# Attention loop: where the narrow score products stand on TensorE

## The chip, the cores and the metric
One Trainium2 chip, eight cores, one program on each: core 2r + h computes half h of batch row r, and no core waits for another. The metric is the device time of the slowest core in microseconds, median over runs. The engines are TensorE (PE, with its weight loads PEld), VectorE (DVE), ScalarE (ACT), GpSimd (POOL) and the DMA queues (SP).

## The reference
One transformer layer on x of 4 x 512 x 128, in float32; the attention part is what the change touches.
```
q, k, v = x @ W + b, as 16 heads of 8 channels
scores = q k^T / sqrt(8), causal mask, softmax over the keys
x = layernorm(x + (attn v) @ Wo + bo)
x_mixed = three-tap mix of x over neighbouring tokens
h = x_mixed @ W1[p] + b1[p];  y_p = h @ W2[p] + b2[p]   for 9 paths p
idx = argmax(tanh(x_mixed @ Wo1 + bo1) @ Wo2 + bo2)      one path per token
x = layernorm(layernorm(x + y_idx) * gamma + beta)
```

## The kernel before
Each core owns two segments of 128 queries, and holds all 512 keys of its row as four slots of 128: BEFORE, FIRST, SECOND, AFTER. The 16 heads are worked on as 8 pairs. The rows of q and k of a pair (`q_rows`, `k_rows`) lie on 128 partitions, the first head on 0 to 63 (called L here), the second on 64 to 127 (H). A score product of one head is therefore a TensorE product over 64 rows, `head_rows(s)`.

The scores are made twice. Once as queries x keys, so that VectorE can take each query's maximum over the keys: `second` (two PSUM banks, one for each head, 512 keys) and `first_b` (one bank, 256 keys of each head). GpSimd splits the negated maxima into three bf16 parts (`split_max`, four operations), TensorE turns these with `shift_rows` into `spare`, and VectorE adds them to the rows of q (`add_shift`). Then the scores are made again as keys x queries with the maximum already in them: `wide` (two banks, three slots of keys) and `narrow` (one bank, slot BEFORE, 256 columns of each head). ScalarE takes the exponential of each (`exp_wide`, `exp_narrow`) into `probs`. Causal masks are added by full-row products with the identity `identb`. After two pairs, `weigh_wide` and `weigh_narrow` multiply four heads' probabilities with v (32 products), and `turn_out` turns the result back.

Nothing is scheduled: every engine's order is written out by hand in one loop of ten steps. In step t, TensorE makes the maximum's scores of pair t and the exponential's scores of pair p = t - 2, and the shift product of pair t - 1. The first and second weighing stand in steps 5 and 7, `turn_out` in 6 and 8, the products of the halo queries (two extra queries a core, `halo_weigh`) in step 2, and the last two weighings behind the loop. Steps 8 and 9 have no maximum's scores.

Every engine waits on counting semaphores. Those that matter here: `wide_filled` and `narrow_filled` let ScalarE begin; `wide_probs` and `narrow_probs` (`s_wide`, `s_narrow`) tell TensorE that a bank was read; `shift_rows_ready` (`s_shift`) that the rows of q are shifted; `first_filled` and `first_reduced` stand for `first_b`; `first_filled_of_first_head` and `s_narrow_half` keep a bank's two halves apart, as both write into one bank.

Of the kernel before, what the change touches and what calls it, by code (L numbers as in the profile page):

```python
# [17 lines left out]
SEG = 128  # L18
HALF = 2 * SEG
SLOTS = T // SEG  # L20
BEFORE, FIRST, SECOND, AFTER = range(SLOTS)
NSEG = 2
NQ = NSEG * SEG + 2
OWNQ = NSEG * SEG
Q0 = SEG - 1
SEG_COL = [1, 1 + SEG]
PAIRS = H // 2
# [27 lines left out]
def program(nc, xw, wqb, wv_in, early, rows_in, halo_in, bv, x_own, x_halo, wo_in, bo, mixg, w1_in, b1_in, w2_in, b2_in,  # L55
            wg1_in, bg1_in, wg2_in, bg2_in, gamma, beta, edge_in, out):
    ctx = ExitStack()
    with ctx:
# [3 lines left out]
        def sem(name):  # L62
            return ctx.enter_context(nc.semaphore(name))
# [17 lines left out]
        ident, identb = sb("ident", [128, 128]), sb("identb", [128, 128], BF16)  # L81
        mask_qk, mask_kq = sb("mask_qk", [128, SEG], BF16), sb("mask_kq", [128, SEG], BF16)
# [7 lines left out]
        k_rows, q_rows = sb("k_rows", [128, PAIRS, T], BF16), sb("q_rows", [128, PAIRS, OWNQ], BF16)  # L90
# [32 lines left out]
        wide, narrow, second, first_b = banks("wide", 2), banks("narrow"), banks("second", 2), banks("first_b")  # L123
# [27 lines left out]
        s_second_mm, s_first_mm, s_smax, s_fmax = sem("second_filled"), sem("first_filled"), sem("second_reduced"), sem("first_reduced")  # L151
        s_qhalo, s_hmm, s_hmax, s_hbias, s_hexp = sem("q_halo_ready"), sem("halo_scores"), sem("halo_max"), sem("halo_bias"), sem("halo_probs")
        s_hT_mm, s_hT, s_hout_mm, s_hsel, s_hind = sem("halo_turned"), sem("halo_turned_taken"), sem("halo_weighed"), sem("halo_own_taken"), sem("halo_indicator")
        s_first_half, s_narrow_half = sem("first_filled_of_first_head"), sem("narrow_filled_of_first_head")
        s_parts, s_shift_mm, s_shift = sem("max_parts_ready"), sem("shift_rows_product"), sem("shift_rows_ready")
        s_wide_mm, s_narrow_mm, s_wide, s_narrow = sem("wide_filled"), sem("narrow_filled"), sem("wide_probs"), sem("narrow_probs")
        s_pv, s_o, s_oT, s_norm = sem("attention_out"), sem("attention_out_taken"), sem("attention_out_turned"), sem("attention_normalised")
# [15 lines left out]
        def head_rows(s):  # L173
            return slice(s * HROWS, (s + 1) * HROWS)
# [5 lines left out]
        def keys(slot):  # L180
            return slice(slot * SEG, (slot + 1) * SEG)
# [457 lines left out]
        def _(pe):  # L639
# [13 lines left out]
            for slot in range(SLOTS):  # L653
                mm = pe.matmul(v_bank[:, keys(slot)], xT_wk[:, keys(slot)], wv[:, :], start=True, stop=True)
# [81 lines left out]
            def max_first(pair, s):  # L736

                if s:
                    pe.wait_ge(s_first_half, pair + 1)
                elif pair == 0:  # L740
                    pe.wait_ge(s_v_raw, 1)
                else:
                    pe.wait_ge(s_fmax, pair)
                r, at = head_rows(s), s * 2 * SEG
                mm = pe.matmul(first_b[:, 0, at:at + 2 * SEG], q_rows[r, pair, seg(0)], k_rows[r, pair, 0:2 * SEG],  # L745
                               start=not s, stop=False, skip_group_check=True)
                if s:
                    both = first_b[:, 0, :].rearrange("r (s c) -> r s c", s=2)[:, :, SEG:]
                    mm = pe.matmul(both, identb[:, :], mask_qk[:, :].unsqueeze(1).broadcast_to([128, 2, SEG]), start=False, stop=True,  # L749
                                   skip_group_check=True)  # L750
                mm.then_inc(s_first_mm if s else s_first_half, 1)

            def shift_rows(pair):

# [7 lines left out]
                                   start=True, stop=True)  # L762
                mm.then_inc(s_shift_mm, 1)

            def wide_fill(pair):

                if pair:
                    pe.wait_ge(s_wide, pair)
                else:
                    pe.wait_ge(s_ksel, SEL_PAIRS - 1)  # L770
                    pe.wait_ge(s_qsel, SEL_PAIRS - 1)
                pe.wait_ge(s_shift, pair + 1)
                for s in range(2):
                    r = head_rows(s)
                    pe.matmul(wide[:, s, 0:OWNQ], k_rows[r, pair, keys(FIRST)], q_rows[r, pair, :], start=True, stop=False)  # L775
                for slot, at in ((SECOND, OWNQ), (AFTER, OWNQ + SEG)):
                    for s in range(2):
                        r = head_rows(s)
                        pe.matmul(wide[:, s, at:at + SEG], k_rows[r, pair, keys(slot)], q_rows[r, pair, seg(1)],  # L779
                                  start=False, stop=False)  # L780
                for s in range(2):
                    causal = wide[:, s, :].rearrange("r (n c) -> r n c", n=2)[:, :, 0:SEG]
                    mm = pe.matmul(causal, identb[:, :], mask_kq[:, :].unsqueeze(1).broadcast_to([128, 2, SEG]), start=False, stop=True)  # L783
                mm.then_inc(s_wide_mm, 1)

            def narrow_fill(pair, s):

                if s:
                    pe.wait_ge(s_narrow_half, pair + 1)
                elif pair:  # L790
                    pe.wait_ge(s_narrow, pair)
                r, at = head_rows(s), s * OWNQ
                mm = pe.matmul(narrow[:, 0, at:at + OWNQ], k_rows[r, pair, keys(BEFORE)], q_rows[r, pair, :], start=True, stop=True)  # L793
                mm.then_inc(s_narrow_mm if s else s_narrow_half, 1)

            def weigh(heads, slots, dst):

# [68 lines left out]
            for step in range(STEPS):  # L866
                p = step - 2
                if step < PAIRS:
                    max_second(step)
                    max_first(step, 0)  # L870
                if 0 <= p < PAIRS:
                    wide_fill(p)
                if step < PAIRS:
                    max_first(step, 1)
                if 0 <= p < PAIRS:
                    narrow_fill(p, 0)
                if 0 <= step - 1 < PAIRS:
                    shift_rows(step - 1)
                if 0 <= p < PAIRS:
                    narrow_fill(p, 1)  # L880
                if step == 0:
                    halo_scores()
                if step == 1:
                    for pair in range(3, SEL_PAIRS):
                        select(pair)
                if step == 1:
                    halo_turn()
                if step == 2:
                    halo_weigh()
                if step in (5, 7):  # L890
                    weigh_wide((step - 5) // 2)
                    weigh_narrow((step - 5) // 2)
                if step in (6, 8):
                    turn_out((step - 6) // 2)
                if step == 8:
                    pe.wait_ge(s_smax, PAIRS)
                    pe.wait_ge(s_hind, 1)
                    pe.matmul(side_bank[:, 0:2], hout[:, :, :].rearrange("r h d -> r (h d)"), hind[:, :], start=True, stop=True).then_inc(s_ha_mm, 1)
# [15 lines left out]
            for n in range(NSEG):  # L914
                mm = pe.transpose(attnT_bank[:, SEG_COL[n]:SEG_COL[n] + SEG], attn[:, n, :], ident[:, :])
# [43 lines left out]
            for g in range(G3):  # L959
                r = GW + (NP if g == G3 - 1 else 0)  # L960
                pe.wait_ge(s_m, g + 1)
                for n in range(NSEG):
                    mm = pe.matmul(y_banks[n][:, 0:D], hid_sel[0:r, g, n * SEG:(n + 1) * SEG], w2[0:r, g, :],
                                   start=False, stop=g == G3 - 1)
# [103 lines left out]
```

## Time and profile before
| | |
|---|---|
| median of 3 runs | 66.04 us (65.97 to 66.21) |
| the profiled execution's own time | 66.2 us |
| its span, slowest core (core 5) | 64.6 us |
| spans of the eight cores | 63.8 to 64.6 us |
| busy: TensorE, VectorE, ScalarE, GpSimd | 53.3, 38.7, 26.0, 22.6 us |

The span runs from the first to the last instruction of the slowest core; the time adds what lies around it. The attention loop with its ten steps fills about 11.7 to 40.4 us of the span, the weighings behind it go to about 43.2, and the output product, the norms and the second part of the layer fill the rest. In rows of the timeline, a row with x2 or x32 merges instructions of one line that follow each other: its start is that of the first, its length reaches to the end of the last. A matmul's length is a model and holds the time in which its result drains; what a product costs the engine is read from one start to the next.

### The profile page before, as it was taken

To read this page: it belongs to the slowest core of one execution; us is meant where nothing else is said; L and a number is where in the kernel's file an instruction comes from. 1 tells how busy PE (TensorE), PEld (TensorE's weight loads), DVE (VectorE), ACT (ScalarE), POOL (GpSimd) and SP (SyncE) were. 2 spreads that over 40 slices of the span, in tenths; PEclk is the share of its full clock that TensorE was granted. 3 is DMA by queue.
4 is the path that set the end of the run, shared out by engine and by line. 5 is a ranking of instruction groups with operands and counts; after the bars stand their busy time and mean duration, and the time that the engine had idled before them with its cause. 6 is when DMAs were issued, how large, how long until landed. Compare 5 with 4: busy or idle time off the path is not lost.

```text
span 64.6 us, 1621 instructions; the slowest of 8 cores (63.8 to 64.6 us)
## 1 busy us (share of the span) xinstructions
PE 53.3 (82%) x440; PEld 29.3 (45%) x440; DVE 38.7 (60%) x106; ACT 26.0 (40%) x44; POOL 22.6 (35%) x78
## 2 busy tenths in 40 slices
PE   3989999998999989999999999998889669680000
PEld 1337844323546435545554645855545138470000
DVE  1988798288948398991689622006464624547830
ACT  0795651900739083754475486640200034300000
POOL 3964678205051304225022264576333100004030
PEclk9999999999999999999999999999999999999855
DMA  0592085256434224520000000000000000000002
GB/s 0 91 262 48 25 264 164 56 115 123 115 81 139 55 42 33 168 72 10 0 0 0 0 0 0 10 0 0 0 0 5 0 0 10 0 0 5 0 0 81
DMA packets 5005, 3.19 MB, mean 49 GB/s; under 512 B 1465, under 2 KB 4772, under 8 KB 4996
## 3 DMA queue, kind: packets, MB, share of 16 engines
q1 hardware_dynamic: 4244, 2.69, 17.0%
q10 hardware_dynamic: 752, 0.39, 2.6%
q8 instruction: 4, 0.07, 0.5%
q14 instruction: 5, 0.04, 0.3%
HBM read 1.97 MB, written 0.92 MB: 45 GB/s over the span
## 4 chain that ended last, share of the span: by engine, by line
PE 73%; DVE 8%; issue 6%; DMA 5%; ACT 1%; POOL 1%; DVEq 1%; ACTq 0%; POOLq 0%
PE first_b L745 5%; PE narrow L793 5%; DMA xT_wk<-in_xw 5%; PE out_b L802 5%; PE wide L783 4%; PE second L731 4%; PE spare L761 3%; PE second L733 3%; PE first_b L749 3%; PE spare L832 2%; PE first_b L802 2%; PE second L802 2%; PE wide L668 2%; PE second L649 2%; PE wide L779 2%
## 5 line engine op out<-in xcount | busy, mean ns | idle before, releaser
L505 DVE TENSOR_REDUCE nmax<-second 128x2 f32<-128x1024 f32 x8 | 9.8, 1224 | 6.1 <-PE second L733 4.4
L418 ACT ACTIVATE probs<-wide 128x1024 f32<-128x1024 f32 x8 | 8.2, 1025 | 7.7 <-PE wide L783 7.7
L315 POOL TENSOR_SCALAR nparts<-nmax 128x4 bf16<-128x4 f32 x8 | 1.7, 208 | 15.3 <-DVE nmax L509 15.3
L354 POOL TENSOR_TENSOR rstd<-mv,minus_half 128x2 f32<-128x2 f32 x3 | 2.1, 700 | 11.3 <-DVE mv L567 11.3
L509 DVE TENSOR_REDUCE nmax<-first_b 128x2 f32<-128x512 f32 x8 | 5.4, 681 | 0.0
L425 ACT ACTIVATE probs<-narrow 128x512 f32<-128x512 f32 x8 | 4.8, 597 | 0.2
L745 PE MATMUL first_b<-k_rows,q_rows 64*128 64x256 bf16 x16 | 4.4, 278 | 0.3
L793 PE MATMUL narrow<-q_rows,k_rows 64*128 64x256 bf16 x16 | 4.5, 279 | 0.1
L514 DVE TENSOR_TENSOR q_rows<-spare,q_rows 128x256 bf16<-128x256 f32 x8 | 3.3, 414 | 1.8 <-PE spare L761 1.8
L832 PE MATMUL spare<-ks,identb 128*128 128x512 bf16 x16 | 4.3, 380 | 0.0
L644 PE MATMUL spare<-const-bfloat16-1.0 128*128 128x512 bf16 x7 | 3.1, 624 | 1.1 <-PEq L1053 1.1
L731 PE MATMUL second<-k_rows,q_rows 64*128 64x512 bf16 x16 | 3.1, 385 | 0.3 <-issue 0.3
L783 PE MATMUL wide<-mask_kq,identb 128*128 128x256 bf16 x16 | 3.1, 278 | 0.0
L802 PE MATMUL out_b<-probs,v 128*32 128x256 f32 (+1 forms) x64 | 3.0, 328 | 0.1
L451 ACT ACTIVATE gate<-second,bg 32x128 f32<-32x128 f32 x1 | 0.4, 358 | 6.4 <-PE second L937 6.4
L473 DVE COPY select_w<-identb 128x48 bf16<-128x48 bf16 (+2 forms) x24 | 2.7, 217 | 0.2 <-DVE identb L477 0.2
L775 PE MATMUL wide<-q_rows,k_rows 64*128 64x256 bf16 x16 | 2.8, 274 | 0.0
L520 DVE RECIPROCAL rden<-first_b 128x8 f32<-128x8 f32 x1 | 0.2, 208 | 4.2 <-PE first_b L826 4.2
L779 PE MATMUL wide<-q_rows,k_rows 64*128 64x128 bf16 x32 | 2.7, 216 | 0.0
L745 PEld LDWEIGHTS first_b<-k_rows,q_rows 64*128 64x128 bf16 x16 | 1.5, 92 | 2.7 <-issue 1.9
L793 PEld LDWEIGHTS narrow<-q_rows,k_rows 64*128 64x128 bf16 x16 | 1.5, 93 | 2.2 <-issue 0.7
L761 PE MATMUL spare<-identb,nparts 128*128 128x128 bf16 x16 | 2.3, 222 | 0.2
(200 smaller groups left out, 117.2 us busy)
## 6 DMA issues: line engine op xcount, KB each, us to landing
k_scratch<-ks SPq DMA_DIRECT2D x3, 128.0 KB, 1.9
k_rows<-k_scratch SPq DMA_DIRECT2D x12, 32.0 KB
w<-in_w SPq DMA_DIRECT2D x2, 144.0 KB
xT_wk<-in_xw SPq DMA_DIRECT2D x1, 192.0 KB, 3.3
q_scratch<-qs SPq DMA_DIRECT2D x1, 192.0 KB, 2.2
q_rows<-q_scratch SPq DMA_DIRECT2D x2, 96.0 KB
xT_wk<-in_xw SPq DMA_DIRECT2D x1, 128.0 KB, 3.4
q_scratch<-qs SPq DMA_DIRECT2D x1, 128.0 KB, 1.9
```

The source lines that it names most:

```text
L418: act.activation(probs[:, h:h + 2, 0:512], wide[:, :, :], ACT.Exp, scale=scale).then_inc(s_wide, 1)
L425: act.activation(probs[:, h:h + 2, 512:768], narrow[:, 0, :].rearrange("r (s c) -> r s c", s=2), ACT.Exp, scale=scale).then_inc(s_narrow, 1)
L505: dve.tensor_reduce(nmax[:, pair % 2, 1, :], second[:, :, :], AX.X, ALU.max, negate=True).then_inc(s_smax, 1)
L509: dve.tensor_reduce(nmax[:, pair % 2, 0, :], first_b[:, 0, :].rearrange("r (s c) -> r s c", s=2), AX.X, ALU.max, negate=True).then_inc(s_f ...
L731: pe.matmul(second[:, s, :], q_rows[r, pair, seg(1)], k_rows[r, pair, :], start=True, stop=False)
L745: mm = pe.matmul(first_b[:, 0, at:at + 2 * SEG], q_rows[r, pair, seg(0)], k_rows[r, pair, 0:2 * SEG], start=not s, stop=False, skip_group_ ...
L761: mm = pe.matmul(shift_bank[:, seg(n)], nparts[:, pair % 2, n].rearrange("r s t -> r (s t)"), identb[:, :], start=True, stop=True)
L779: pe.matmul(wide[:, s, at:at + SEG], k_rows[r, pair, keys(slot)], q_rows[r, pair, seg(1)], start=False, stop=False)
L783: mm = pe.matmul(causal, identb[:, :], mask_kq[:, :].unsqueeze(1).broadcast_to([128, 2, SEG]), start=False, stop=True)
L793: mm = pe.matmul(narrow[:, 0, at:at + OWNQ], k_rows[r, pair, keys(BEFORE)], q_rows[r, pair, :], start=True, stop=True)
L802: mm = pe.matmul(dst[32 * i:32 * i + 32, cols], v[:, slot, h, :], probs[:, h % 8, at:at + cols.stop - cols.start], start=slot == FIRST, st ...
L832: pe.matmul(dst, identb[:, :], ks[:, 0, :], start=True, stop=True)
```

## The change
Two things move on TensorE, and nothing on the other engines. The narrow product of the second head (H) goes ahead of the wide products, behind the first half (L) of `first_b`; that of the first head (L) goes behind the second half (H) of `first_b`. For that, the mask product of `first_b` becomes a function of its own and comes behind the second narrow product, with the shift product behind it. The wait on `s_narrow` belongs to whichever narrow product is issued first, so it now stands ahead of the wide products, and `s_narrow_half` counts the second head's product.

```diff
             def max_first(pair, s):
...
-                if s:
-                    both = first_b[:, 0, :].rearrange("r (s c) -> r s c", s=2)[:, :, SEG:]
-                    mm = pe.matmul(both, identb[:, :], mask_qk[:, :].unsqueeze(1).broadcast_to([128, 2, SEG]), start=False, stop=True,
-                                   skip_group_check=True)
-                mm.then_inc(s_first_mm if s else s_first_half, 1)
+                if not s:
+                    mm.then_inc(s_first_half, 1)
+
+            def mask_first():
+
+                both = first_b[:, 0, :].rearrange("r (s c) -> r s c", s=2)[:, :, SEG:]
+                pe.matmul(both, identb[:, :], mask_qk[:, :].unsqueeze(1).broadcast_to([128, 2, SEG]), start=False, stop=True,
+                          skip_group_check=True).then_inc(s_first_mm, 1)
...
             def narrow_fill(pair, s):
 
-                if s:
+                if not s:
                     pe.wait_ge(s_narrow_half, pair + 1)
                 elif pair:
                     pe.wait_ge(s_narrow, pair)
                 r, at = head_rows(s), s * OWNQ
                 mm = pe.matmul(narrow[:, 0, at:at + OWNQ], k_rows[r, pair, keys(BEFORE)], q_rows[r, pair, :], start=True, stop=True)
-                mm.then_inc(s_narrow_mm if s else s_narrow_half, 1)
+                mm.then_inc(s_narrow_half if s else s_narrow_mm, 1)
...
             def wide_fill(pair):
...
                 pe.wait_ge(s_shift, pair + 1)
+                narrow_fill(pair, 1)
                 for s in range(2):
...
                 if step < PAIRS:
                     max_first(step, 1)
                 if 0 <= p < PAIRS:
                     narrow_fill(p, 0)
+                if step < PAIRS:
+                    mask_first()
                 if 0 <= step - 1 < PAIRS:
                     shift_rows(step - 1)
-                if 0 <= p < PAIRS:
-                    narrow_fill(p, 1)
```

TensorE's products in step 3 of the loop, before, from the first half of `first_b` to the last narrow product (the names behind "waits" are semaphores; a half product shows its columns, and its rows are those of one head):
```order
L745 MATMUL first_b<-k_rows,q_rows 128x256 [waits first_reduced]
L775 MATMUL wide<-q_rows,k_rows 128x256 [waits wide_probs,shift_rows_ready]
L775 MATMUL wide<-q_rows,k_rows 128x256
L779 MATMUL wide<-q_rows,k_rows 128x128 x4
L783 MATMUL wide<-mask_kq,identb 128x2x128 x2
L745 MATMUL first_b<-k_rows,q_rows 128x256 [waits first_filled_of_first_head]
L749 MATMUL first_b<-mask_qk,identb 128x2x128
L793 MATMUL narrow<-q_rows,k_rows 128x256 [waits narrow_probs]
L761 MATMUL spare<-identb,nparts 128x128 [waits max_parts_ready,shift_rows_ready]
L761 MATMUL spare<-identb,nparts 128x128
L793 MATMUL narrow<-q_rows,k_rows 128x256 [waits narrow_filled_of_first_head]
```
The same step of TensorE after the change:
```order
L745 MATMUL first_b<-k_rows,q_rows 128x256 [waits first_reduced]
L775 MATMUL narrow<-q_rows,k_rows 128x256 [waits wide_probs,shift_rows_ready,narrow_probs]
L789 MATMUL wide<-q_rows,k_rows 128x256 x2
L793 MATMUL wide<-q_rows,k_rows 128x128 x4
L797 MATMUL wide<-mask_kq,identb 128x2x128 x2
L745 MATMUL first_b<-k_rows,q_rows 128x256 [waits first_filled_of_first_head]
L775 MATMUL narrow<-q_rows,k_rows 128x256 [waits narrow_filled_of_second_head]
L753 MATMUL first_b<-mask_qk,identb 128x2x128
L764 MATMUL spare<-identb,nparts 128x128 [waits max_parts_ready,shift_rows_ready]
L764 MATMUL spare<-identb,nparts 128x128
```
One narrow product and its wait on `narrow_probs` moved ahead of the wide products, the other from behind the mask to ahead of it, and mask and shift product became neighbours. Steps 2 to 7 all have this form; in step 2 the narrow product has no `narrow_probs` to wait for.

TensorE at the end of the loop, step 9 and the start of the third weighing, before:
```order
L775 MATMUL wide<-q_rows,k_rows 128x256 [waits wide_probs,shift_rows_ready]
L775 MATMUL wide<-q_rows,k_rows 128x256
L779 MATMUL wide<-q_rows,k_rows 128x128 x4
L783 MATMUL wide<-mask_kq,identb 128x2x128 x2
L793 MATMUL narrow<-q_rows,k_rows 128x256 [waits narrow_probs]
L793 MATMUL narrow<-q_rows,k_rows 128x256 [waits narrow_filled_of_first_head]
L802 MATMUL first_b<-probs,v 32x256 [waits first_reduced,wide_probs]
```
and after:
```order
L775 MATMUL narrow<-q_rows,k_rows 128x256 [waits wide_probs,shift_rows_ready,narrow_probs]
L789 MATMUL wide<-q_rows,k_rows 128x256 x2
L793 MATMUL wide<-q_rows,k_rows 128x128 x4
L797 MATMUL wide<-mask_kq,identb 128x2x128 x2
L775 MATMUL narrow<-q_rows,k_rows 128x256 [waits narrow_filled_of_second_head]
L806 MATMUL first_b<-probs,v 32x256 [waits first_reduced,wide_probs]
```
Here no product of `first_b` is left to stand beside: in steps 8 and 9 the first narrow product, with its wait, heads the step, and the second stands alone behind the wide masks.

## Rows read from the trace of the kernel before
**Rows 1.** The page: the chain that ended last, and the granted clock in 40 slices
```profile
PEclk9999999999999999999999999999999999999855
...
PE 73%; DVE 8%; issue 6%; DMA 5%; ACT 1%; POOL 1%; DVEq 1%; ACTq 0%; POOLq 0%
```
**Rows 2.** Timeline of TensorE, step 2: start us, length us, engine, line, operation
```profile
17.87 0.39 PE L731 MATMUL second<-k_rows,q_rows 64*128 64x512 bf16 x2
...
18.41 0.28 PE L745 MATMUL first_b<-k_rows,q_rows 64*128 64x256 bf16 x1
18.42 0.38 PE L775 MATMUL wide<-q_rows,k_rows 64*128 64x256 bf16 x2
...
18.84 0.39 PE L783 MATMUL wide<-mask_kq,identb 128*128 128x256 bf16 x2
19.17 0.28 PE L745 MATMUL first_b<-k_rows,q_rows 64*128 64x256 bf16 x1
19.38 0.28 PE L749 MATMUL first_b<-mask_qk,identb 128*128 128x256 bf16 x1
19.59 0.28 PE L793 MATMUL narrow<-q_rows,k_rows 64*128 64x256 bf16 x1
19.81 0.28 PE L761 MATMUL spare<-identb,nparts 128*128 128x128 bf16 x2
20.02 0.28 PE L793 MATMUL narrow<-q_rows,k_rows 64*128 64x256 bf16 x1
20.25 1.16 PE L709 MATMUL out_b<-v,hprobT 128*32 128x144 f32 x8
21.35 0.39 PE L731 MATMUL second<-k_rows,q_rows 64*128 64x512 bf16 x2
```
**Rows 3.** Timeline of ScalarE, steps 2 and 5; in brackets idle before, and releaser
```profile
19.33 1.02 ACT L418 ACTIVATE probs<-wide 128x1024 f32<-128x1024 f32 x1 [1.02 <-PE wide L783]
...
28.27 1.02 ACT L418 ACTIVATE probs<-wide 128x1024 f32<-128x1024 f32 x1 [1.10 <-PE wide L783]
...
29.19 0.59 ACT L425 ACTIVATE probs<-narrow 128x512 f32<-128x512 f32 x1
```
**Rows 4.** Timeline, steps 2, 4 and 5: VectorE, GpSimd, and what TensorE starts behind them
```profile
19.79 0.68 DVE L509 TENSOR_REDUCE nmax<-first_b 128x2 f32<-128x512 f32 x1
...
24.83 1.22 DVE L505 TENSOR_REDUCE nmax<-second 128x2 f32<-128x1024 f32 x1 [0.27 <-PE second L733]
...
25.97 0.68 DVE L509 TENSOR_REDUCE nmax<-first_b 128x2 f32<-128x512 f32 x1
...
26.57 0.41 DVE L514 TENSOR_TENSOR q_rows<-spare,q_rows 128x256 bf16<-128x256 f32 x1
...
27.12 0.28 PE L775 MATMUL wide<-q_rows,k_rows 64*128 64x256 bf16 x2
...
27.94 0.22 POOL L318 TENSOR_TENSOR nparts<-nmax_rest,nparts 128x4 bf16<-128x4 f32 x1
...
28.42 0.28 PE L761 MATMUL spare<-identb,nparts 128*128 128x128 bf16 x2
```
**Rows 5.** Timeline, marks of steps 5 to 9 on TensorE and VectorE
```profile
29.01 1.51 PE L802 MATMUL out_b<-probs,v 128*32 128x256 f32 x32
...
30.45 0.39 PE L731 MATMUL second<-k_rows,q_rows 64*128 64x512 bf16 x2
...
32.98 0.41 DVE L514 TENSOR_TENSOR q_rows<-spare,q_rows 128x256 bf16<-128x256 f32 x1
...
34.42 1.22 DVE L505 TENSOR_REDUCE nmax<-second 128x2 f32<-128x1024 f32 x1
...
37.02 0.28 PE L775 MATMUL wide<-q_rows,k_rows 64*128 64x256 bf16 x2
...
38.00 0.27 PE L761 MATMUL spare<-identb,nparts 128*128 128x128 bf16 x2
...
39.11 0.28 PE L775 MATMUL wide<-q_rows,k_rows 64*128 64x256 bf16 x2
...
40.42 1.51 PE L802 MATMUL first_b<-probs,v 128*32 128x256 f32 x32
```

More of the change, by code:

```diff
@@ L153, in program @@
         s_hT_mm, s_hT, s_hout_mm, s_hsel, s_hind = sem("halo_turned"), sem("halo_turned_taken"), sem("halo_weighed"), sem("halo_own_taken"), sem("halo_indicator")
-        s_first_half, s_narrow_half = sem("first_filled_of_first_head"), sem("narrow_filled_of_first_head")
+        s_first_half, s_narrow_half = sem("first_filled_of_first_head"), sem("narrow_filled_of_second_head")
         s_parts, s_shift_mm, s_shift = sem("max_parts_ready"), sem("shift_rows_product"), sem("shift_rows_ready")
@@ L763, in shift_rows, with narrow_fill @@
                 mm.then_inc(s_shift_mm, 1)
+            def narrow_fill(pair, s):
+                if not s:
+                    pe.wait_ge(s_narrow_half, pair + 1)
+                elif pair:
+                    pe.wait_ge(s_narrow, pair)
+                r, at = head_rows(s), s * OWNQ
+                mm = pe.matmul(narrow[:, 0, at:at + OWNQ], k_rows[r, pair, keys(BEFORE)], q_rows[r, pair, :], start=True, stop=True)
+                mm.then_inc(s_narrow_half if s else s_narrow_mm, 1)
             def wide_fill(pair):
@@ L784, in wide_fill @@
                 mm.then_inc(s_wide_mm, 1)
-            def narrow_fill(pair, s):
-                if s:
[L789 to L793, printed above, removed]
-                mm.then_inc(s_narrow_mm if s else s_narrow_half, 1)
             def weigh(heads, slots, dst):
```

## The prediction
> **What bounds the kernel now.** I read the page first. The chain that ended last is TensorE for 73% of the span, and the granted clock stands at 9 tenths or more until the last three slices [rows 1]: the attention loop runs at the 2.4 GHz level. Then the timeline, TensorE alone, of one step [rows 2]. The reader is to see a packing rule in the start times. Two opposite-half products of 256 columns cost one: first_b (0-63) starts at 18.41, wide at 18.42, and all of first_b, wide and its four later products are over by 18.84. Two full-row products of 256 columns take 18.84 to 19.17 = 0.33. So 256 columns stream in about 0.11 us, and each change between half-row and full-row products costs about 0.11 more. A lone product of 256 columns between changes therefore takes a slot of 0.21 to 0.22: first half b, its mask, narrow, shift product and narrow stand at 19.17, 19.38, 19.59, 19.81, 20.02. That is what the two narrow products cost now: two slots, 0.43 a step.
>
> But TensorE is not alone. ScalarE's exponential of wide starts 0.49 after the wide masks (18.84 to 19.33); the exponential of narrow follows it by 0.92 at the least (28.27 to 29.19) and takes about 0.60 (0.59 in its row) [rows 3]. VectorE's three operations follow each other 1.14 and 0.60 apart (24.83, 25.97, 26.57), the max of first starts 0.41 after first_b's mask (19.38 to 19.79), and TensorE's wide products wait for VectorE's shift add: 26.57 plus 0.41, and 0.14 later, at 27.12, they start; 0.55 in all. GpSimd's four operations end at 28.16 and the shift product starts at 28.42, which is 2.45 after the max that they split (25.97) [rows 4]. These are the rings that can take over.
>
> **The change part by part.** Arithmetic, VectorE, ScalarE, GpSimd and both DMA queues keep their programs; only TensorE's order and one semaphore's sense change. Narrow(second head, H for rows 64-127) is issued behind first_b's first half (rows 0-63, L), narrow(L) behind first_b's second half (H), in another PSUM bank each time. First_b's mask then comes after narrow(L), with the shift product right behind it.
>
> Beside first_b, an opposite-half narrow costs nothing if it overlaps: in L first_b and wide already stand one behind the other while H is idle. Beyond overlap, mask and shift product are now both full-row, so one change between them goes: 0.11. From the second half of first_b to what follows the last narrow, before: 19.17 to 20.25 = 1.08. After: 0.21 (pair) + 0.11 (mask) + 0.23 (shift) = 0.55. A step limited by TensorE alone gains 0.53.
>
> The price from both sides: an overlap costs between 0 and 0.11 (the full columns). I take 0.01, as between 18.41 and 18.42. The shift behind the mask costs 0.11 to 0.21; I take 0.11, as two full-row products do at 18.84. The Trainium skill, TensorE: Matmul & The Clock Gate (Measured speedup vs the span model), gives four row-packed products of 32 rows a speedup of 3.07, not 4; as an estimate a packed pair of 256 columns would then take 0.03 us more, and two pairs in each of eight steps at most 0.5 us more, so 65.6. The trace speaks against it for two halves: from second's pair of 512 columns to first_b, 17.87 to 18.41, is 0.54, which is just 0.21 for the pair, 0.11 for two masks of 128 and 0.11 for each of two changes, with no room for the 0.06 that the pair would take more [rows 2].
>
> The new wait is the point of the change that the sum turns on. Before, narrow(L) waited for the previous pair's narrow exponential, and stood behind the wide masks. Now narrow(H) has this wait, **ahead of the wide products**. Queued behind it on TensorE: wide, its masks, first_b's second half, its mask, the shift product. For them wait ScalarE, VectorE and GpSimd. The ring is: wide masks +0.49 exponential of wide, +0.92 exponential of narrow, +0.60 its end, +0.14 to TensorE (as from VectorE [rows 4]), +0.43 narrow(H) and wide to the masks (with narrow(H) late it no longer lies beside first_b, so H streams three times 256 columns plus a change) = 2.58 a step. Before, the masks' path from this wait did not exist. Steps of TensorE alone would now take 1.84, so this ring binds wherever no weighing hides it.
>
> Now the loop, in the page's times, from step 2.
> Step 2 (pair 0 has nothing to wait for): masks 18.84, shift at 19.49, halo product at 19.72 instead of 20.25; step 3 starts at 21.35 − 0.53 = 20.82.
> Step 3: masks 0.97 into the step (18.84 − 17.87), 21.79. Max of first: mask at 20.82 + 1.51, +0.41 = 22.74; shift add 23.34; wide may start at 23.89. Narrow exponential ends 21.79 + 0.49 + 0.92 + 0.60 = 23.80; narrow(H) of step 4 starts at 23.94. The two rings are nearly level.
> Step 4: masks 24.37, max of first 24.37 + 0.33 + 0.21 + 0.41 = 25.32. Step 5: masks 24.37 + 2.58 = 26.95; second half 27.28, mask 27.49; the shift product waits for GpSimd, 25.32 + 2.45 = 27.77. Weighing starts 0.37 later (28.42 to 29.01 is 0.59, of which 0.22 is narrow's slot), at 28.14 instead of 29.01: 0.87 won, 0.53 of it in step 2 and none between the masks of steps 3 and 5.
> Step 6 starts at 30.45 − 0.87 = 29.58 [rows 5]. Masks 30.55, all ScalarE work long done; narrow(H) of step 7 starts 2.15 later (0.49 + 0.92 + 0.60 + 0.14) at 32.70, its masks 33.13. Max of first 29.58 + 1.51 + 0.41 = 31.50, shift add 32.10, next max of second 1.44 later (32.98 to 34.42) 33.54, max of first 34.68.
> Step 7: shift product at 31.50 + 2.45 = 33.95, weighing 34.32, over 1.44 later (29.01 to 30.45) at 35.76. The shift add ends its part at 34.68 + 0.60 + 0.55 = 35.83: wide of step 8 starts there instead of 37.02. Masks 36.26.
> Step 8: shift product 34.68 + 2.45 = 37.13 (38.00 before), TensorE ready 37.13 + 1.11 − 0.21 = 38.03 (38.00 to 39.11, less the narrow slot); but the narrow exponential lets narrow(H) start only at 36.26 + 2.15 = 38.41. Masks 38.84, narrow(L) 39.17, third weighing 0.23 later at 39.40 instead of 40.42.
> The loop gives 1.02 us. Behind it the last two weighings, the output product and both norms follow with their lengths unchanged, and the program before step 2 is the same. Profiled execution 66.2 − 1.02 = 65.2; the runs' median is 0.16 below that execution, so 65.0. I say **65.1**.
>
> **The rivals.**
> (a) *The halves do not overlap* in the new pairs. For: none of the rows has first_b and narrow side by side. Against: first_b and wide. The narrow slots then cost their columns: 0.11 at first_b's second half in each step, 0.11 more at narrow(H) where it isn't late. The same walk gives steps 3 at 21.03, the first weighing about 28.6, the third 40.05: 0.37 won, 65.7 to 65.8.
> (b) *The narrow exponential does not bind*, because narrow(H) finds it done. Then VectorE's shift add binds at almost the same times (23.89 for 23.94, 32.65 for 32.70), and only step 8 gets 38.05 for 38.41: 64.7.
> (c) *Slower: the new ring is longer than counted.* Once, at 28.27, the wide exponential started 0.82 behind its masks (27.12 + 0.33), not 0.49 [rows 3, 4]; and narrow can follow wide by its full 1.02. Such a lateness, 0.33 and 0.10, was harmless while nothing stood behind narrow's wait. Put into the ring at steps 3, 4, 6 or 7 and 8 it costs up to four times 0.43 = 1.7, and the kernel goes to 66.8. It decides from 1.02 / 4 = 0.26 a ring. Against it: it shows in one step of eight, under a weighing that would still hide it.
> (d) *The change does nothing to the time*, if the loop is really paced by VectorE. Its own spacing is 1.14 + 0.60 + 0.41 = 2.15 a step; the step from 26.57 (shift add) to the next max of second behind the weighing, which can't come before 30.45, is far longer, and even at 24.83 it had waited 0.27 for TensorE [rows 4, 5]. Only between weighings could it be so, and there the walk above already counts it.
>
> **How the numbers follow.** The forecast 0.55; (a) 0.10; (b) 0.10; (c) 0.12; (d) 0.02; and 0.11 for mixtures, with one late exponential or one slot kept, 65.4 to 66.3, near no change. A measurement of this kernel tells about 0.5% (0.33 us), so faster ends at 65.7. Faster: forecast, (b), a third of (a) and half the mixtures, 0.74. Same: 0.14. Slower: 0.12. The range goes from (b) with a little less, 64.6, to 66.0, which takes in (a) and most mixtures; (c) is left out.
>
> **What would show it.** Right: narrow starts within 0.02 of first_b or of wide, and fewer than 0.25 us between first_b's second half and its mask; in steps 4, 5, 7, 8 and 9 TensorE idle ahead of the first narrow, released by ScalarE; the first weighing near 28.1, the third near 39.4; from the wide masks of step 4 to those of step 5, and from step 8's to step 9's, about 2.58. Wrong: a mask of first_b 0.3 or more behind its second half (a); no idle time before narrow (b); exponentials of wide starting over 0.6 behind their masks in several steps (c).

## The result, and the profile after

Over 20 executions each, the changed kernel against the kernel before stands at a ratio of **0.9864, 95% interval 0.9835 to 0.9893**: 1.4% less, or 0.9 us of 66.2. The ratio compares only each kernel's undisturbed executions, those within 1.5% of its fastest, and of the changed kernel's 20 these are four. Over all 20 the medians are 66.25 us after and 66.19 us before, and why these two are so near is half of what this study found. The changed kernel's executions fall into two heaps: of 32 in all (20, and 12 more in a later comparison), 10 took 65.04 to 65.64 us and 22 took 66.02 to 67.32. The executions of before lie at 65.89 to 66.42 in the first comparison, with one at 67.69. In the later one the medians of all executions are 65.77 after and 66.11 before: six of 12 were in the lower heap there.

The mechanism first, on a core that kept its clock. Core 0 of the changed kernel spans 63.0 us. TensorE in step 2, from the start of the step to the next; it answers to [rows 2]:

```profile
17.17 0.39 PE L731 MATMUL second<-k_rows,q_rows 64*128 64x512 bf16 x2
...
17.71 0.28 PE L745 MATMUL first_b<-k_rows,q_rows 64*128 64x256 bf16 x1
17.71 0.28 PE L775 MATMUL narrow<-q_rows,k_rows 64*128 64x256 bf16 x1
...
18.14 0.39 PE L797 MATMUL wide<-mask_kq,identb 128*128 128x256 bf16 x2
18.47 0.28 PE L745 MATMUL first_b<-k_rows,q_rows 64*128 64x256 bf16 x1
18.47 0.28 PE L775 MATMUL narrow<-q_rows,k_rows 64*128 64x256 bf16 x1
18.68 0.28 PE L753 MATMUL first_b<-mask_qk,identb 128*128 128x256 bf16 x1
18.80 0.28 PE L764 MATMUL spare<-identb,nparts 128*128 128x128 bf16 x2
19.01 1.18 PE L709 MATMUL out_b<-v,hprobT 128*32 128x144 f32 x8
20.12 0.39 PE L731 MATMUL second<-k_rows,q_rows 64*128 64x512 bf16 x2
```

The reader is to see two pairs with one start each, 17.71 and 18.47; from first_b to the wide masks 0.43 as before, with a narrow product more in it; 0.21 from the second pair to the mask; 0.12 from the mask to the shift product. The step takes 2.95 instead of 3.48.

Between weighings the new wait is there. Timeline of core 0, steps 3 to 5 and the start of the first weighing, what answers to [rows 3] and [rows 4]; the brackets give idle time ahead and what ended it:

```profile
21.59 1.02 ACT L418 ACTIVATE probs<-wide 128x1024 f32<-128x1024 f32 x1 [1.45 <-PE wide L797]
22.51 0.59 ACT L425 ACTIVATE probs<-narrow 128x512 f32<-128x512 f32 x1
22.65 0.41 DVE L514 TENSOR_TENSOR q_rows<-spare,q_rows 128x256 bf16<-128x256 f32 x1
...
23.31 0.27 PE L775 MATMUL narrow<-q_rows,k_rows 64*128 64x256 bf16 x1 [0.17 <-ACT probs L425]
...
23.73 0.39 PE L797 MATMUL wide<-mask_kq,identb 128*128 128x256 bf16 x2
24.22 1.02 ACT L418 ACTIVATE probs<-wide 128x1024 f32<-128x1024 f32 x1 [1.12 <-PE wide L797]
25.14 0.59 ACT L425 ACTIVATE probs<-narrow 128x512 f32<-128x512 f32 x1
25.93 0.27 PE L775 MATMUL narrow<-q_rows,k_rows 64*128 64x256 bf16 x1 [0.17 <-ACT probs L425]
26.35 0.39 PE L797 MATMUL wide<-mask_kq,identb 128*128 128x256 bf16 x2
27.45 0.81 PE L806 MATMUL out_b<-probs,v 128*32 128x256 f32 x13
```

This is the ring, once round: masks 23.73, exponential of wide 24.22 (+0.49), of narrow 25.14 (+0.92), narrow product 25.93 (+0.79), masks 26.35 (+0.42): 2.62 us. The marks of steps 8 and 9 on the same core, and the third weighing, which answer to [rows 5]:

```profile
35.26 0.27 PE L775 MATMUL narrow<-q_rows,k_rows 64*128 64x256 bf16 x1 [0.18 <-issue]
...
37.82 0.27 PE L775 MATMUL narrow<-q_rows,k_rows 64*128 64x256 bf16 x1 [0.54 <-ACT probs L425]
...
38.24 0.39 PE L797 MATMUL wide<-mask_kq,identb 128*128 128x256 bf16 x2
38.57 0.28 PE L775 MATMUL narrow<-q_rows,k_rows 64*128 64x256 bf16 x1
```

The third weighing begins at 38.78, 21.61 us behind the start of step 2 at 17.17; before it was 40.42 - 17.87 = 22.55. I call this stretch **the loop** below. It gave 0.94 us, and what follows it is as long as it was (63.0 - 38.78 = 24.2, before 64.6 - 40.42 = 24.2).

Now the other heap. The page is that of core 7, the slowest, 64.4 us of span in an execution of 66.07 us; its chain and its clock answer to [rows 1]:

```profile
PEclk9999999999999999999999985699999999999975
...
PE 62%; DVE 11%; issue 10%; POOL 8%; ACT 2%; DVEq 1%; POOLq 0%; ACTq 0%
```

Three slices in the middle stand at 5 to 8 tenths. By the microsecond on core 7 (length; busy time and count of TensorE, weight loads, VectorE, ScalarE, GpSimd; granted clock; DMA):

```profile
37.00:38.00 1.00, 0.46 (x8) 0.35 (x8) 0.40 (x3) 0.50 (x2) 0.49 (x5) 1.00 0.00 0
38.00:39.00 1.00, 1.00 (x11) 0.31 (x11) 0.00 (x0) 0.23 (x1) 0.44 (x5) 0.55 0.06 16
39.00:40.00 1.00, 1.00 (x14) 0.52 (x17) 0.00 (x0) 1.00 (x3) 0.50 (x4) 0.50 0.00 0
40.00:41.00 1.00, 1.00 (x21) 0.78 (x16) 0.00 (x0) 0.34 (x1) 0.86 (x2) 0.50 0.00 0
41.00:42.00 1.00, 1.00 (x20) 0.52 (x16) 0.00 (x0) 0.19 (x1) 0.58 (x3) 0.75 0.00 0
```

The granted clock is 1.00 until 38, with TensorE busy 0.46 of the last microsecond, the one in which it waits 0.54 us for the exponential; then it is 0.50, the 1.2 GHz level, for a little over three. The end of step 9 and the third weighing lie in these:

```profile
38.93 2.75 PE L806 MATMUL first_b<-probs,v 128*32 128x256 f32 x32
```

2.75 us, where 1.51 is usual: 1.24 us more. Step 9 is longer too: core 7 began step 2 at 16.98, so its loop is 21.95 instead of 21.61, 0.34 more. Together that is 1.58, and core 2, which began step 2 at 17.00 and kept its clock, spans 62.8 for core 7's 64.4. Core 0 had the same 0.54 us of waiting and kept its clock. So the change gives 0.9 us on every core, and on some cores of most executions takes 1.6 back; as the slowest core is the time, one of eight is enough. Not all of the upper heap is of this kind: in three of its 22 executions (67.32, 66.87 and 66.49) the slowest core has 65.7, 65.2 and 64.8 us at a mean clock of 0.970, 0.966 and 0.964, a hold-up that the kernel before has too and that is met again below.

### The profile page after: what moved, and what is told of

The parts are those of the page before. It is cut to its first block, busy times and chain, and to the rows that moved or that the text cites. A ratio compares the mean times of both kernels' runs of the same rounds, so it can differ in the third digit from the quotient of the medians.

```text
span 64.4 us, 1621 instructions; the slowest of 8 cores (62.8 to 64.4 us)
## 1 busy us (share of the span) xinstructions
PE 51.6 (80%) x440; PEld 28.3 (44%) x440; DVE 37.5 (58%) x106; ACT 25.1 (39%) x44; POOL 22.9 (36%) x78
## 4 chain that ended last, share of the span: by engine, by line
PE 62%; DVE 11%; issue 10%; POOL 8%; ACT 2%; DVEq 1%; POOLq 0%; ACTq 0%
PE first_b L745 5%; PE out_b L806 5%; PE first_b L806 4%; PE wide L797 4%; PE second L731 4%; PE narrow L775 3%; PE second L733 2%; PE first_b L753 2%; PE spare L836 2%; POOL select_w L279 2%; PE second L806 2%; DVE nmax L505 2%; PE out_b L709 2%; PE wide L668 2%; DVE xmix L584 2%
## 5 line engine op out<-in xcount | busy, mean ns | idle before, releaser
L806 PE MATMUL first_b<-probs,v 128*32 128x256 f32 (+1 forms) x32 | 2.7, 523 | 0.0
```

The costliest lines, as they stand in the source:

```text
L806: mm = pe.matmul(dst[32 * i:32 * i + 32, cols], v[:, slot, h, :], probs[:, h % 8, at:at + cols.stop - cols.start], start=slot == FIRST, st ...
```

## The experiments

The loop of each kernel is measured on a core that kept its clock; the runs' ratio is to the kernel before on the same chip. Cores are counted as fallen when their mean granted clock over the whole span is under 0.94. That bound misses many: core 7 above stands at 0.955, and so do some cores that never fell in the loop, as the clock is low in the last slices of every core. The last column therefore counts the executions with a core at 0.957 or less that is also at least 1.0 us longer than the kernel's median core (than the core that kept its clock, where the exponential is done twice); in the changed kernel these are 31 cores of 256. The cores of the kernel before were recorded in 47 executions, not in the 20 of the first comparison.

| kernel | loop, us | ratio, interval | executions | cores under 0.94 | executions with a long core |
|---|---|---|---|---|---|
| before | 22.55 | | 47 | 0 of 376 | 0 |
| changed | 21.61 | 0.9864 (0.9835 to 0.9893); 0.9867 (0.9839 to 0.9894) | 32 | 15 of 256 | 20 |
| narrow(L) pair alone | 21.87 | 0.9972 (0.9926 to 1.0017) | 12 | 8 of 96 | 6 |
| narrow(H) pair alone | 22.00 | 0.9915 (0.9889 to 0.9941) | 4 | 1 of 32 | 1 |
| same halves side by side | 22.34 | 0.9964 (0.9926 to 1.0003) | 10 | 10 of 80 | 7 |
| narrow(H) behind wide | 21.27 | 0.9839 (0.9797 to 0.9880); 0.9799 (0.9766 to 0.9832) | 12 | 0 of 96 | 0 |
| changed, step 8 filled | 21.61 | 0.9902 (0.9871 to 0.9933) | 6 | 0 of 48 | 0 |
| behind wide, step 8 filled | 21.53 | 0.9874 (0.9835 to 0.9912) | 6 | 0 of 48 | 0 |
| changed, exponential twice | 23.11 | none; 71.0 to 71.5 us | 3 | 12 of 24 | 3 |
| before, exponential twice | 22.76 | none; 68.2 us | 1 | 1 of 8 | 1 |

**Do the halves overlap?** The halves were exchanged, so that each narrow product stands beside a product over the same rows:

```diff
                 pe.wait_ge(s_shift, pair + 1)
-                narrow_fill(pair, 1)
+                narrow_fill(pair, 0)
...
                 if 0 <= p < PAIRS:
-                    narrow_fill(p, 0)
+                    narrow_fill(p, 1)
```
(with the waits and counts of `narrow_fill` exchanged to match)

> The changed kernel with the halves exchanged: the narrow product of the first head beside first_b's first half (both rows 0 to 63), that of the second head beside the second half (both rows 64 to 127). Order of kinds, changes between half-row and full-row products and waits stay; only the overlap is taken away. Theory: the overlap of opposite halves is worth the columns, 0.11 us at each pair: first_b's second half to its mask 0.32 instead of 0.21, first_b to the wide masks 0.54 instead of 0.43 where nothing waits; from step 2 to the third weighing 22.2 us instead of 21.6 (22.55 before), 65.7. Rival: the gain is the spared change between products of half and full rows and the merged place, not the overlap; then the trace shows 0.21 and 0.43 as in the changed kernel, and 65.1.

Step 2 of this kernel on core 0, from first_b to the mask:

```profile
18.07 0.28 PE L745 MATMUL first_b<-k_rows,q_rows 64*128 64x256 bf16 x1
18.09 0.28 PE L789 MATMUL wide<-q_rows,k_rows 64*128 64x256 bf16 x1
18.20 0.27 PE L775 MATMUL narrow<-q_rows,k_rows 64*128 64x256 bf16 x1
...
18.62 0.39 PE L797 MATMUL wide<-mask_kq,identb 128*128 128x256 bf16 x2
18.94 0.28 PE L745 MATMUL first_b<-k_rows,q_rows 64*128 64x256 bf16 x1
19.06 0.27 PE L775 MATMUL narrow<-q_rows,k_rows 64*128 64x256 bf16 x1
19.26 0.28 PE L753 MATMUL first_b<-mask_qk,identb 128*128 128x256 bf16 x1
```

0.55 instead of 0.43 to the wide masks, 0.32 instead of 0.21 to the mask, narrow 0.12 to 0.13 behind first_b instead of with it. The theory's numbers are these, and the loop is 22.34 where 22.2 was expected. So the overlap is real and worth 22.34 - 21.61 = 0.73 us of the loop's 0.94; what the spared change of kind and the place give without it is 0.21. By the executions this kernel is no gain: the ratio rests on two of ten (65.76 and 65.94), and the median of all ten is 66.99 against 66.11 before. Its trace has the changed kernel's wait in step 8, too:

```profile
38.92 0.27 PE L775 MATMUL narrow<-q_rows,k_rows 64*128 64x256 bf16 x1 [0.54 <-ACT probs L425]
```

**Which pair gives what?** The first kernel has only narrow(L) beside first_b's second half, the other only narrow(H) beside its first half. The first, against the kernel before:

```diff
                 if 0 <= p < PAIRS:
                     narrow_fill(p, 0)
+                if step < PAIRS:
+                    mask_first()
                 if 0 <= step - 1 < PAIRS:
                     shift_rows(step - 1)
```

> One part of the change alone: the narrow product of the first head beside first_b's second half, the mask behind it; the narrow product of the second head stays behind the shift product, and no wait for the narrow exponential stands ahead of wide. Theory: a step that TensorE alone paces gains 0.32 (one slot of 0.21 and one change of 0.11) instead of 0.53, but the ring through the narrow exponential is gone; walking the steps with the same rows gives the first weighing at 28.35 (29.01 before) and the third at 39.76 (40.42 before): 0.66 won, 65.4, ratio 0.990, and no clock falls, because TensorE never waits long in step 8. Rival: the whole gain comes from the pair beside first_b's first half; then within 0.2 us of before.

Its loop, 17.85 to 39.72, is 21.87: 0.68 won, where 0.66 was expected. Two clauses missed. Its clock does fall, on 8 cores of 96. And the time of 65.4 at a ratio of 0.990 was not reached: the interval, 0.9926 to 1.0017, ends above it. Two of the seven executions that the ratio counts (66.49 and 66.56) have a fallen core; the five without take 65.71 to 65.98, where eight of the kernel before on this chip took 66.04 to 66.40. So the loop's rows show 0.68 won and the executions about 0.4; what takes the rest isn't known. Nor was TensorE without a wait in step 8; here the shift product waits for GpSimd:

```profile
37.31 0.27 PE L764 MATMUL spare<-identb,nparts 128*128 128x128 bf16 x2 [0.35 <-POOL nparts L318]
```

The other part, against the changed kernel:

```diff
-                if 0 <= p < PAIRS:
-                    narrow_fill(p, 0)
                 if step < PAIRS:
                     mask_first()
+                if 0 <= p < PAIRS:
+                    narrow_fill(p, 0)
```

> The other part of the change alone: the narrow product of the second head ahead of the wide products, beside first_b's first half, with its wait; that of the first head back behind first_b's mask. Theory: a step that TensorE paces gains one slot, 0.21 to 0.22, and the ring through the narrow exponential is there as in the full change; walking the steps gives 28.61 for the first weighing and 39.95 for the third (29.01 and 40.42 before): loop 22.08 us, 0.47 won, 65.6 in runs without a fallen clock; clocks fall as in the full change, since TensorE waits in step 8 as long. Rival: the wait costs more than the pair gives, so the time is that of before or more.

Loop 22.00 (17.60 to 39.60): 0.55 won, 0.47 expected. In step 2, which TensorE paces, the parts add up: it takes 3.17 with narrow(L)'s pair, 3.27 with narrow(H)'s and 2.95 with both, for 3.48 before. Over the loop the two sum to 1.23 and together give 0.94. The likely reason is the ring through the narrow exponential, which has TensorE wait 0.17 us in steps 4 and 5 once both are in; it was not taken apart step by step.

**Is the ring through the narrow exponential real?** It is done twice, once into a spare tile, in the changed kernel and in the one before:

```diff
                 act.wait_ge(s_narrow_mm, pair + 1)
+                act.activation(junk_narrow[:, :], narrow[:, 0, :], ACT.Exp, scale=scale)
```

> The changed kernel with the narrow exponential done twice on ScalarE (the first time into a spare tile), 0.55 to 0.6 us more before it releases TensorE. Theory of the ring through the narrow exponential: it binds between weighings, at steps 4 and 5 (0.55 each), 7 (about 0.4) and 8 to 9 (0.6 to 0.75): the loop from step 2 to the third weighing takes 23.8 us instead of 21.6. Rival: VectorE's and GpSimd's ring binds and ScalarE has slack; then under 0.5 us more.

> The kernel before the change, with the narrow exponential done twice as in the run on the changed kernel, where each second exponential came 0.48 us behind the first and the loop from step 2 to the third weighing took 1.50 us more (23.11 for 21.61 on the core that kept its clock). Theory: before the change nothing but a narrow product waits for this exponential, and late in the step, so it has slack: the loop takes at most 0.4 us more than 22.55, TensorE never waits for it over 0.2 us, and no core's clock falls. Rival: ScalarE's own load is what costs, wherever the wait stands; then 1.5 us more here too.

Changed kernel, core 4 (the one that kept its clock), steps 8 and 9:

```profile
38.05 0.59 ACT L426 ACTIVATE junk_narrow<-narrow 128x512 f32<-128x512 f32 x1
...
38.52 0.60 ACT L427 ACTIVATE probs<-narrow 128x512 f32<-128x512 f32 x1
39.27 0.27 PE L777 MATMUL narrow<-q_rows,k_rows 64*128 64x256 bf16 x1 [1.28 <-ACT probs L427]
...
40.22 1.51 PE L808 MATMUL first_b<-probs,v 128*32 128x256 f32 x32
```

TensorE's wait grows from 0.54 to 1.28. The loop grows by 1.50, from 21.61 to 23.11. Against the start of step 2 the first narrow product comes later by 0.52 in step 4, by 0.96 in step 5, by 1.14 in step 7, by 1.02 in step 8 and by 1.51 in step 9: four rings of 0.42 to 0.52, about what the second exponential adds behind the first (38.05 to 38.52), less what slack under the weighings gives back. I had reckoned 0.55 to 0.6 each, 2.2 in all. The same edit on the kernel before costs 0.21 (22.55 to 22.76). ScalarE's load is the same in both, so it is the wait's place that makes the difference. But the claim that no clock would fall in the kernel before missed: with the exponential doubled, core 7 of it fell at about 41 us, though TensorE's longest wait for the narrow exponential there was 0.15 us.

On seven cores of the changed kernel with the doubled exponential the clock fell, on two of them (cores 0 and 7) twice, and the spans went up to 69.4 us:

```profile
core 0: 68.8 us, clock 0.889
core 1: 66.1 us, clock 0.953
...
core 4: 64.4 us, clock 0.957
...
core 6: 67.6 us, clock 0.915
core 7: 69.4 us, clock 0.893
```

More waiting of TensorE, more falls: 5.9% of cores under 0.94 in the changed kernel, half of them here. Nor do they all stand behind step 8: on cores 0 and 7 the clock first fell at 26.4 and 27.3 us, behind the waits of 0.60 us in steps 4 and 5.

**Does filled idle time keep the clock?** Two products of 512 columns go where TensorE waits in step 8:

```diff
                     pe.matmul(side_bank[:, 0:2], ...).then_inc(s_ha_mm, 1)
+                    keep_clock(2, second[:, 0])
```

> The changed kernel with two idle-time products of 512 columns in step 8, behind the halo product, into the second's bank that nothing reads then; everything else as changed. On one core of the changed kernel's trace the granted clock stands at 0.50 from 38 to 41 us, right behind 0.54 us of TensorE waiting for the narrow exponential, and its third weighing takes 2.75 us instead of 1.51. Theory: that wait, which the change made, is what lets the clock fall on one core or another; with the wait filled no core's clock falls in the loop, all cores span 62.8 to 63.6 us, and the time is 65.1 (ratio to the kernel before 0.984) in every run. Rival: the clock falls for another reason (the denser products of the loop, or chance); then one core or more still spans over 64 us in most runs, and their time stays at 66.0 to 66.5.

Timeline of core 0:

```profile
37.51 0.38 PE L836 MATMUL second<-ks,identb 128*128 128x512 bf16 x1 [0.16 <-DVE q_rows L514]
...
37.89 0.27 PE L775 MATMUL narrow<-q_rows,k_rows 64*128 64x256 bf16 x1
...
38.84 1.51 PE L806 MATMUL first_b<-probs,v 128*32 128x256 f32 x32
```

The fill costs nothing, as the loop (17.23 to 38.84) is 21.61 again, and no core of 48 fell. Five of six executions took 65.51 to 65.78, the sixth 66.78 with a core of 65.1 us at a clock of 0.974. That is the other hold-up. On this chip nine of 17 executions of the kernel before took 67.5 to 68.1 us with such a core. Where a trace caught it, it lies ahead of the loop: in the kernel with both edits below, cores 1 and 4 span 65.1 and 65.0 us, begin step 2 at 19.38 and 19.23 where core 0 begins at 17.64, and have loops of 21.51 and 21.52.

The expectation's 65.1 in every run and a ratio of 0.984 were not met (0.9902), nor was its bound of 63.6 us for all cores (up to 64.1 in the five undisturbed executions). The executions without a fall are no faster than without the fill (65.04 to 65.64, in other comparisons); what goes is the upper heap. The changed kernel wasn't run beside this one, but the kernel with the narrow(L) pair alone was, on the same chip in the same hour, and has a long core in 6 of 12 executions: at that rate none in six comes by chance once in 64. By the changed kernel's own rate of cores under 0.94, 15 in 256, zero in 48 would come once in 18.

**A better place for the wait.** On rows 64 to 127 there is as much room behind the wide half-row products as ahead of them:

```diff
                 pe.wait_ge(s_shift, pair + 1)
-                narrow_fill(pair, 1)
                 for s in range(2):
                     ...
                     pe.matmul(wide[:, s, at:at + SEG], ...)
+                narrow_fill(pair, 1)
                 for s in range(2):
                     causal = ...
```

> The changed kernel, but the narrow product of the second head stands behind the wide half-row products and ahead of the wide masks, with its wait; it has a free place there on rows 64 to 127. Theory of the two rings: the ring through the narrow exponential gets 0.21 shorter (the wide products run before the wait), wide waits for VectorE alone, and the loop ends 0.2 to 0.4 us earlier than in the changed kernel: 64.8, ratio 0.980; TensorE's wait in step 8 is cut in two, so fewer cores lose their clock. Rival: VectorE's and GpSimd's ring binds everywhere, so the time is that of the changed kernel, 65.1, with the same falls of the clock. Second rival: the product behind the wide ones isn't hidden (0.11 us a step), 65.5 or more.

> The kernel with the second head's narrow product behind the wide half-row products, again, beside the changed kernel. Its loop was 0.34 us shorter in the trace (step 2 to third weighing 21.27 for 21.61), and no core's mean clock was under 0.955 in 48. Theory: 64.8 to 65.2, ratio 0.982 to 0.984, no clock falls here either. Rival: the lack of falls was chance; then one core in seven falls here as in the changed kernel.

Core 0 of the second run, step 9:

```profile
37.22 0.28 PE L788 MATMUL wide<-q_rows,k_rows 64*128 64x256 bf16 x2
...
37.57 0.27 PE L775 MATMUL narrow<-q_rows,k_rows 64*128 64x256 bf16 x1
37.77 0.39 PE L797 MATMUL wide<-mask_kq,identb 128*128 128x256 bf16 x2
38.09 0.28 PE L775 MATMUL narrow<-q_rows,k_rows 64*128 64x256 bf16 x1
...
38.35 1.51 PE L806 MATMUL first_b<-probs,v 128*32 128x256 f32 x32
```

The wide products now run while the exponential is being made. From the narrow product to the masks it takes 0.20 instead of 0.42, and the ring is shorter by that. The loop is 21.27 (17.08 to 38.35), 0.34 less than in the changed kernel. The ratio of the second run, 0.9799 (0.9766 to 0.9832), lies wholly under the changed kernel's on the same chip, 0.9867 (0.9839 to 0.9894); that of the first run, on another chip, 0.9839 (0.9797 to 0.9880), does not. The medians of all executions say the same: 64.88 in the second run, for 65.77 of the changed kernel and 66.11 of the kernel before beside it; in the first run 65.82, for 67.50 before. No core of 96 fell, where 5.6 would by the changed kernel's rate, and none of 12 executions has a long core, where the changed kernel beside it has one in 6 of 12. Five of the 12 took 65.92 to 66.72 all the same, with a core of 64.3 to 65.1 us at a clock of 0.965 to 0.972, the hold-up that the kernel before has too. This is the version that beats both.

> The changed kernel again, on the same chip and beside the kernel below, to count the cores whose clock falls. Theory: most runs have at least one core at a mean granted clock of 0.93 to 0.957 and a span of 64.3 us or more beside cores of 63, about one core in seven, and these runs take 66.0 to 66.8; the others 65.1. Rival: the falls belonged to one chip or one hour; then none of the 48 core-executions shows one and every run takes 65.1.

The changed kernel beside it split again: six executions of 65.08 to 65.40, six of 66.13 to 66.77, each of these with at least one core of 64.3 to 65.1 us at a mean clock of 0.932 to 0.956. So the falls came back in another hour, though rarer than one core in seven: 9 of 96 here.

Both edits together:

> Both edits together: the narrow product of the second head behind the wide half-row products, and two idle-time products in step 8. Theory: 64.8 in every run (ratio 0.980), no core over 63.6 us. If the two products push step 9 back because the wait is now shorter (0.2 us left), 65.0. Rival: no gain over the keep-clock kernel alone, 65.1.

The loop is 21.53 (17.64 to 39.17): the fill, made for a wait of 0.54, stands in the way of a shorter one and costs 0.26. The warning in the expectation held in kind, but the time is longer than either of its figures, 64.8 and 65.0: the ratio is 0.9874 (0.9835 to 0.9912) and five of six executions took 65.30 to 65.71. Its rival, no gain over the fill alone (0.9902, 0.9871 to 0.9933), is not excluded by the times; the loop is 0.08 shorter.

## Why the prediction was right, and what it left out

Measured against the start of step 2, the walk through the steps held to within 0.13 us at every mark:

| mark, from the start of step 2 | predicted | core 0 |
|---|---|---|
| start of step 3 | 2.95 | 2.95 |
| narrow(H) of step 4 | 6.07 | 6.14 |
| wide masks of step 5 | 9.08 | 9.18 |
| first weighing | 10.27 | 10.28 |
| start of step 6 | 11.71 | 11.72 |
| narrow(H) of step 7 | 14.83 | 14.91 |
| second weighing | 16.45 | 16.41 |
| narrow(H) of step 8 | 17.96 | 18.09 |
| narrow(H) of step 9 | 20.54 | 20.65 |
| third weighing | 21.53 | 21.61 |

- *The gain of a step that TensorE paces*, 0.53: measured 3.48 - 2.95 = 0.53.
- *The overlap at 0.01*: measured 0.00 between the starts, 0.43 to the wide masks. The Trainium skill, TensorE: Matmul & The Clock Gate (Measured speedup vs the span model), states a speedup of 3.07 for four packed products of 32 rows; carried over to two halves as an estimate, that would be 0.03 more at each pair. The trace shows none for two halves, and the measurement decides.
- *The ring of 2.58*: measured 2.62 at steps 4 to 5 and 38.24 - 35.68 = 2.56 at steps 8 to 9. One term was small: from the exponential's end to TensorE I took 0.14, as from VectorE; it is 22.51 + 0.59 = 23.10 to 23.31, 0.21.
- *Step 8 to start at VectorE's shift add plus 0.55*: 34.59 to 35.26 is 0.67, the largest single miss, 0.12. The narrow exponential had ended at 34.50, so it was done, and TensorE's row there names no releaser; the sign that I gave, idle time released by ScalarE, did not show in step 8. Why the extra 0.12 is there stays open.
- *The sum*: 1.02 forecast for the loop, 0.94 measured; the time, 65.1, against a ratio that makes 65.1 of the 66.04 it was made for (0.9864 x 66.04). That it agrees to the tenth is in part luck: the sum said 65.0, a tenth was put on it without a term, and the loop gave 0.08 less than the sum had.
- *Rival (a)*, no overlap: false; with the overlap taken away the loop wins 0.21, where 0.37 had been walked, so the overlap is worth more than the walk gave it.
- *Rival (b)*, no binding exponential: false; TensorE waits for it in steps 4, 5, 7 and 9 (0.17, 0.17, 0.17 and 0.54 us), and doubling it costs 1.50 us.
- *Rival (c)*, a longer ring: the exponential of wide stood 0.49 behind its masks at 23.73 and 35.68, as in the forecast; the lateness seen once before stayed under the first weighing (26.35 to 27.17, 0.82).

What failed is not a term but an omission. I wrote that the loop runs at the 2.4 GHz level, saw 9 tenths in every slice of the loop before, and never asked whether the kernel would stay there once TensorE waits. I had the wait itself, with its place and length (step 8, 38.03 to 38.41 by the forecast, 0.54 in the trace), and priced it as the ring's 0.36 us. Its other price is a clock at 0.50 over step 9 and a weighing, 1.6 us on the core that it hits. By the medians of all executions, 66.25 against 66.19, that has eaten the gain in the first comparison, and more than half of it in the second (65.77 against 66.11); the interval I gave, 64.6 to 66.0, holds the undisturbed executions and not the median of all 20.

That a thinner TensorE makes the falls is supported by their counts: none in 376 in the kernel before, 15 in 256, then 12 in 24 with the exponential doubled, none in 192 where step 8's wait is shortened, filled or both (96, 48 and 48). The kernels with other waits in step 8 fit in: equal halves, with the same 0.54 us, fell on 10 of 80, and narrow(H) alone, also with 0.54 us, on 1 of 32. The kernel with narrow(L) alone has 0.35 us for GpSimd there and fell on 8 of 96; narrow(H) behind wide has 0.24 us and fell on none. That it is the wait in step 8 and nothing else is not shown: with the exponential doubled two cores fell behind steps 4 and 5, the kernel before with it doubled lost one core's clock with 0.15 us of waiting, and for the two kernels with 8 and 10 fallen cores no trace holds a fall.

## What to carry to other kernels

Read the packing of half-row products from start times, and count the changes between half-row and full-row products as well as the columns; both were worth about 0.11 us a piece here. When a product is moved ahead of others, its waits move too: put it as late in its free place as the overlap allows, here behind the wide products and not ahead of them, which was worth another 0.34 us. Fill idle time only where it is long enough: two products of 512 columns were free in a wait of 0.54 us and cost 0.26 us in a shorter one. And a change that takes work off TensorE or lets it wait needs every core's granted clock over many executions, since one fallen core of eight sets the time.

## What the runs showed of the hardware that I had not expected

- The granted clock falls on single cores, with the others of the die at 1.00: core 7 at 0.50 from 38 to about 41.5 us with cores 0 to 6 undisturbed, behind a microsecond in which TensorE was busy for 0.46. The same 0.46 on core 0 left its clock alone. In the kernel with the doubled exponential core 4 kept its clock through a microsecond with nothing at all on TensorE (38 to 39 us), while the seven others fell at some point of the loop.
- Under a fallen clock a weighing takes 2.75 us for 1.51, and on core 7 the whole fall cost 1.6 us.
- Two exponentials of 0.59 us, one behind the other on ScalarE, start 0.47 to 0.50 apart (38.05 and 38.52 above, 26.82 and 27.32 on core 0 of the kernel before with the exponential doubled); work added there costs less than its length.
